# A graph network on one core: cells in 363 groups with two sums each, instead of 378 groups with one

**Profiler page.** The page is one execution under the profiler, slowest core; times in us unless marked ns, Lnnn a source line. Parts: engine busy times, 40 slices in busy tenths (PEclk is TensorE's granted clock), DMA queues, the critical chain, the costliest instruction groups (busy, mean ns, idle before and its releaser), DMA issues.

```text
span 6062.3 us, 155031 instructions
## 1 busy us (share of the span) xinstructions
PE 4265.3 (70%) x33941; PEld 3652.1 (60%) x33942; DVE 4251.6 (70%) x14043; ACT 2878.2 (47%) x10526; POOL 4108.3 (68%) x4203
## 2 busy tenths in 40 slices
PE   2543799999666666653333333899999879999997
PEld 1322799998655555643333333777777667777775
DVE  7999777777666666644434434888888768888886
ACT  0322688887333333332222222555555535555553
POOL 0476666665577777737777776777777747777774
PEclk9766555555566555565555555555555555555555
DMA  3433455554222222221111112111111211111113
GB/s 130 118 107 102 114 138 137 137 138 126 37 40 41 41 41 40 41 56 26 26 26 26 26 26 27 25 26 26 26 26 26 25 21 26 26 26 26 26 26 21
DMA packets 592846, 325.71 MB, mean 54 GB/s; under 512 B 220792, under 2 KB 528049, under 8 KB 592748
## 3 DMA queue, kind: packets, MB, share of 16 engines
q0 software_dynamic: 133952, 126.24, 12.2%
q1 hardware_dynamic: 444972, 189.53, 12.0%
q10 hardware_dynamic: 13824, 8.78, 0.5%
HBM read 241.98 MB, written 82.18 MB: 53 GB/s over the span
## 4 chain that ended last, share of the span: by engine, by line
POOL 31%; issue 26%; PE 13%; DVE 12%; SPq 10%; DMA 7%; ACT 1%; DVEq 1%; POOLq 0%; ACTq 0%
POOL xg L583 30%; SPq L660 8%; DMA xg<-conv_nodes,gidx 4%; PE PS L796 3%; DVE qT_all L1551 2%; PE PS L786 2%; DVE qT_all L1552 2%; PE PS L907 1%; PE PS L1013 1%; SPq L667 1%; PE PS L776 1%; PE PS L819 1%; DMA xg<-relation_nodes,gidx 1%; DMA big<-edges_by_source 1%; POOL edges_by_destination L560 1%
## 5 line engine op out<-in xcount | busy, mean ns | idle before, releaser
L583 POOL DMA_INDIRECT xg<-conv_nodes,gidx x1712 | 1621.1, 947 | 634.3 <-issue 470.1
L560 POOL DMA_INDIRECT edges_by_destination<-row,slot_i x810 | 884.1, 1092 | 601.5 <-ACT slot_i L1080 367.8
L583 POOL DMA_INDIRECT xg<-relation_nodes,gidx x832 | 785.2, 944 | 342.7 <-issue 246.6
L583 POOL DMA_INDIRECT xg<-source_part,gidx x832 | 810.3, 974 | 294.8 <-issue 252.3
L1857 DVE TENSOR_TENSOR OUT<-OUT,PS 128x65 f32 (+1 forms) x1664 | 370.1, 222 | 764.0 <-PE PS L1013 542.1
L1013 PE MATMUL PS<-xg,sort_b 128*128 128x64 f32 x1664 | 408.7, 427 | 642.3 <-DVE sort_b L2134 327.3
L796 PE MATMUL PS<-xg,sort_b 128*128 128x66 f32 x3424 | 832.2, 425 | 35.2 <-issue 31.4
L796 PEld LDWEIGHTS PS<-xg,sort_b 128*128 128x128 f32 x3424 | 767.6, 329 | 76.7 <-issue 59.1
L1013 PEld LDWEIGHTS PS<-xg,sort_b 128*128 128x128 f32 x1664 | 370.5, 328 | 681.1 <-issue 637.6
L907 PE MATMUL PS<-qT_all,xg 128*128 x3024 | 730.1, 423 | 41.0 <-DVE xg L1766 39.8
L907 PEld LDWEIGHTS PS<-qT_all,xg 128*128 128x128 f32 x3024 | 688.1, 333 | 58.9 <-issue 57.9
(11 more groups left out here) (361 smaller groups left out, 9419.9 us busy)
## 6 DMA issues: line engine op xcount, KB each, us to landing
big<-edges_by_source SPq DMA_DIRECT2D x1512, 64.0 KB
edges_by_source<-sort_a SPq DMA_DIRECT2D x125, 320.0 KB, 3.0
xg<-conv_nodes,gidx POOLq DMA_INDIRECT x1712
edges_by_destination<-feat SPq DMA_DIRECT2D x1, 15688.0 KB, 46.3
rows<-edges_by_destination SPq DMA_DIRECT2D x208, 74.0 KB
xg<-source_part,gidx POOLq DMA_INDIRECT x832
xg<-relation_nodes,gidx POOLq DMA_INDIRECT x832
edges_by_destination<-row,slot_i POOLq DMA_INDIRECT x810
```

The lines of the kernel that those rows point to most:

```text
L560: pool.indirect_dma_start(out=t_edge1[:, :], in_=row1[:, j, c * RF:(c + 1) * RF], in_offset=None, out_offset=bass.IndirectOffsetOnAxis(ap= ...
L583: pool.indirect_dma_start(out=xg[:, g.ring, j, cols], out_offset=None, in_=table[:, :], in_offset=bass.IndirectOffsetOnAxis(ap=gidx[:, g.r ...
```

**Timings so far.**

- median of 3 runs: 6059.74 us (6059.35 to 6069.95)
- profiled execution: 6064.16 us, span 6062.3 us
- groups of cells, first to last add (L1774): 643.8 to 1508.2 us
- busy between 900 and 1100 us, of 200: PE 192.19, DVE 154.20, ACT 172.16, POOL 136.99
- granted clock there: 0.50
- DMA share there: 0.53, 138 GB/s

**Reference program.**

```python
src = jnp.concatenate([_s, _d, _loop]); dst = jnp.concatenate([_d, _s, _loop])   # each edge has its reverse
norm = jnp.sqrt(jnp.sum(H * H, axis=1, keepdims=True))
Hn = H / jnp.maximum(norm, EPS)
scores = jnp.sum(Hn[row] * Hn[col], axis=1)
m = jax.ops.segment_max(scores, row, num_segments=num_nodes)
e = jnp.exp(scores - m[row])
s = jax.ops.segment_sum(e, row, num_segments=num_nodes)
out = jax.ops.segment_sum((e / s[row])[:, None] * H[col], row, num_segments=num_nodes)
...
x = _layernorm(x + _L0_gnn_ref(x, src, dst, 3125), axis=-1)
x = _layernorm(x + _L1_gnn_ref(x, edge_index, edge_attr_32, ...), axis=-1)      # message network with a GRU
x = _layernorm(x + _L2_gnn_ref(x, L2_gnn_W, edge_weight, src, dst, edge_type_8), axis=-1)
x = _layernorm(x + _L3_gnn_ref(x, edge_index, edge_weight1, ...), axis=-1)      # two attention convolutions
```

**Modification.** A group still has four tiles, but it is now two halves of two tiles. A row of cells is padded to a multiple of two tiles instead of four, so 363 groups are enough. TensorE closes one sum after two tiles and starts a second beside it in the same bank; VectorE reads two offsets and adds each half to its own block of OUT, the second add after the first is done. The offset tables have an entry per half. A round of ranking, packing and scattering stands beside nine groups instead of ten, so the loops are unrolled over 18 groups instead of 20, and the ring of loaded exponentials has nine slots instead of ten. 37 x 9 = 333 groups have a round beside them, then 30 have none (before: 370 and 8).

```diff
--- before.py
+++ after.py
@@ -75,12 +75,13 @@
 CENTRE = SIDE * SIDE // 2
 PADS = EC
 SIDE_PADS = PADS + NT * NT
-TAIL = SIDE_PADS + NT * (G - 1)
+TAIL = SIDE_PADS + NT * (LANES - 1)
 NO_KEY = (NT * SIDE - CENTRE) * BUCKET + PAD_KEY
 RANK_PARTS = 7
-CELL_ROUND = 10
+CELL_ROUND = 9
 CELL_UNROLL = 2 * CELL_ROUND
-NC = 378
+NC = 363
+CL = G // LANES
 ROUNDS_BESIDE = (1, 3, 5, 7, 8, 9, 11, 12, 13, 15, 16, 17, 19, 20, 21, 22)
 RANKS_BESIDE = {1: 1, 5: 1, **{m: sum(min(max(t // 2, 0), 10) == m - 8 for t in ROUNDS_BESIDE) for m in range(8, 19)}}
 EARLY = sum(RANKS_BESIDE.values())
@@ -95,8 +96,8 @@
 CHUNKS_BESIDE = [24, 8, 0, 8, 0, 8, 0, 9, 0, 9, 0, 10, 0, 11, 0, 11, 0, 11, 0, 11, 0, 5, 0]
 HOT = 90
 FILL = 16
-assert TAIL <= NC * G <= KEYS - -(-(EP * EC - EDGES) // P) and NODES < SIDE * P and EC % HOT == 0
-assert (EDGES + NT * NT * (P - 1)) // P + NT * (G - 1) <= NC * G
+assert TAIL <= KEYS and NC * G <= KEYS - -(-(EP * EC - EDGES) // P) and NODES < SIDE * P and EC % HOT == 0
+assert LANES == G // LANES and (EDGES + NT * NT * (P - 1)) // P + NT * (LANES - 1) <= NC * G
 assert NSLOT // P % FILL == 0 and NT * SIDE <= SIDE * SIDE and CENTRE * BUCKET == 1 << 24
 
 
@@ -208,9 +209,9 @@
         lo_s = sb("lo_s", [P, NC * G])
         lo_d = sb("lo_d", [P, NC * G])
         cell_i = lo_s[:, 0:NT * NT].bitcast(i32)
-        sum_at = tables[0:1, 0:NC].bitcast(i32)
-        block_of_s = tables[0:1, NC:2 * NC]
-        block_of_d = tables[0:1, 2 * NC:2 * NC + NC * G].rearrange("p (g j) -> p g j", j=G)
+        sum_at = tables[0:1, 0:NC * LANES].bitcast(i32)
+        block_of_s = tables[0:1, NC * LANES:2 * NC * LANES]
+        block_of_d = tables[0:1, 2 * NC * LANES:2 * NC * LANES + NC * G].rearrange("p (g j) -> p g j", j=CL)
         x_rows = qT_all[:, :].rearrange("p (t f) -> p t f", f=P)
         code_nodes = xT[0:1, 0:NC * G].bitcast(i32)
         code_blocks = xT[0:1, NC * G:2 * NC * G].bitcast(i32)
@@ -376,7 +377,8 @@
         passes = [None, Pass(1, None), Pass(2, None), Pass(3, 0), Pass(4, 1)]
 
         class Cells:
-            squares, sources, onehots, counts, weights, sum, acc = (Count(s, 0, NC) for s in CELL.values())
+            squares, sources, onehots, counts, weights, sum, acc = (
+                Count(s, 0, NC, LANES if n == "sums_added" else 1) for n, s in CELL.items())
 
 
         def pair(name):
@@ -904,8 +906,9 @@
                 wait_done(pe, Cells.acc, g, back=2)
                 pe.nop(nofuse=True)
                 for j in range(G):
-                    last = mm(banks(4 + g.par)[:, 0:NV], cellw[:, g.par, tile(j)],
-                              qT_all[:, ds(at_d[j], NV)], start=(j == 0), stop=(j == G - 1))
+                    lane = j // CL
+                    last = mm(banks(4 + g.par)[:, lane * NV:(lane + 1) * NV], cellw[:, g.par, tile(j)],
+                              qT_all[:, ds(at_d[j], NV)], start=(j % CL == 0), stop=(j % CL == CL - 1))
                 last.then_inc(Cells.sum.sem, 1)
 
             def step(at):
@@ -1600,11 +1603,11 @@
                 link(V.scalar_tensor_tensor(pads, tiles_, float(P), found, ALU.mult, ALU.subtract))
                 link(V.tensor_reduce(side[0][:, :], tiles_.rearrange("p (s d) -> p s d", d=NT), AX.X, ALU.add))
                 link(V.tensor_copy(side_i[:, :], side[0][:, :]))
-                link(V.tensor_scalar(side_i[:, :], side_i[:, :], G - 1, None, ALU.bitwise_and))
+                link(V.tensor_scalar(side_i[:, :], side_i[:, :], CL - 1, None, ALU.bitwise_and))
                 link(V.tensor_copy(side[0][:, :], side_i[:, :]))
-                link(V.tensor_scalar(side[0][:, :], side[0][:, :], -1.0, float(G), ALU.mult, ALU.add))
+                link(V.tensor_scalar(side[0][:, :], side[0][:, :], -1.0, float(CL), ALU.mult, ALU.add))
                 link(V.tensor_copy(side_i[:, :], side[0][:, :]))
-                link(V.tensor_scalar(side_i[:, :], side_i[:, :], G - 1, None, ALU.bitwise_and))
+                link(V.tensor_scalar(side_i[:, :], side_i[:, :], CL - 1, None, ALU.bitwise_and))
                 link(V.tensor_copy(side[0][:, :], side_i[:, :]))
 
 
@@ -1616,10 +1619,10 @@
                 V.memset(t[:, TAIL:KEYS], float(NO_KEY))
                 link(V.tensor_tensor(t[:, PADS:SIDE_PADS], pads, work, ALU.mult))
                 link(V.tensor_scalar(side[1][:, :], first_key, float((SIDE - 1) * BUCKET), None, ALU.add))
-                extra = t[:, SIDE_PADS:TAIL].rearrange("p (v c) -> p v c", c=G - 1)
-                link(V.tensor_tensor(extra, side[0][:, :].unsqueeze(2).broadcast_to([P, NT, G - 1]),
-                                     vrow[:, 0:G - 1].unsqueeze(1).broadcast_to([P, NT, G - 1]), ALU.is_gt))
-                link(V.tensor_tensor(extra, extra, side[1][:, :].unsqueeze(2).broadcast_to([P, NT, G - 1]), ALU.mult))
+                extra = t[:, SIDE_PADS:TAIL].rearrange("p (v c) -> p v c", c=CL - 1)
+                link(V.tensor_tensor(extra, side[0][:, :].unsqueeze(2).broadcast_to([P, NT, CL - 1]),
+                                     vrow[:, 0:CL - 1].unsqueeze(1).broadcast_to([P, NT, CL - 1]), ALU.is_gt))
+                link(V.tensor_tensor(extra, extra, side[1][:, :].unsqueeze(2).broadcast_to([P, NT, CL - 1]), ALU.mult))
                 V.tensor_scalar(t[:, PADS:TAIL], t[:, PADS:TAIL], float(NO_KEY), None, ALU.add)
 
 
@@ -1733,14 +1736,14 @@
                 link(V.tensor_scalar(row_i, row_i, CENTRE, None, ALU.bitwise_xor))
                 link(V.tensor_scalar(of_d, row_i, SIDE - 1, None, ALU.bitwise_and))
                 link(V.tensor_scalar(row_i, row_i, SIDE.bit_length() - 1, None, ALU.arith_shift_right))
-                of_d3 = of_d.rearrange("p (g j) -> p g j", j=G)
-                of_s = row_i.rearrange("p (g j) -> p g j", j=G)[:, :, 0]
-                V.tensor_scalar(code_nodes.rearrange("p (g j) -> p g j", j=G), of_d3, float(NT - 1), float(P), ALU.min, ALU.mult)
+                of_d3 = of_d.rearrange("p (g j) -> p g j", j=CL)
+                of_s = row_i.rearrange("p (g j) -> p g j", j=CL)[:, :, 0]
+                V.tensor_scalar(code_nodes.rearrange("p (g j) -> p g j", j=CL), of_d3, float(NT - 1), float(P), ALU.min, ALU.mult)
                 V.tensor_scalar(sum_at, of_s, float(NT - 1), float(NV), ALU.min, ALU.mult)
                 V.tensor_scalar(block_of_d, of_d3, float(NT - 1), float(NT * P * P * 4), ALU.min, ALU.mult)
                 link(V.tensor_scalar(block_of_s, of_s, float(NT - 1), float(P * P * 4), ALU.min, ALU.mult))
-                link(V.tensor_tensor(code_blocks.rearrange("p (g j) -> p g j", j=G), block_of_d,
-                                     block_of_s.unsqueeze(2).broadcast_to([1, NC, G]), ALU.add))
+                link(V.tensor_tensor(code_blocks.rearrange("p (g j) -> p g j", j=CL), block_of_d,
+                                     block_of_s.unsqueeze(2).broadcast_to([1, NC * LANES, CL]), ALU.add))
 
 
                 dve.wait_ge(s_tab[1], 25)
@@ -1767,11 +1770,15 @@
                         .then_inc(Cells.weights.sem, 1)
 
                 def add_cells(g):
-                    b = dve.value_load(sum_at[0:1, ds(g.k, 1)], min_val=0, max_val=(NT - 1) * NV)
+                    b = nc.values_load_multi_w_load_instructions(
+                        sum_at[0:1, ds(g.k * LANES, LANES)], engines=[mybir.EngineType.DVE], min_val=0, max_val=(NT - 1) * NV,
+                        skip_runtime_bounds_check_because="the offsets are clamped to the last block when they are written")[1]
                     wait_done(dve, Cells.sum, g)
-                    wait_done(dve, Cells.acc, g, back=1)
-                    o = OUT[:, ds(b, NV)]
-                    V.tensor_tensor(o, o, banks(4 + g.par)[:, 0:NV], ALU.add).then_inc(Cells.acc.sem, 1)
+                    for lane in range(LANES):
+                        if not (g.static and g.k + lane == 0):
+                            dve.wait_ge(Cells.acc.sem, g.k * LANES + lane)
+                        o = OUT[:, ds(b[lane], NV)]
+                        V.tensor_tensor(o, o, banks(4 + g.par)[:, lane * NV:(lane + 1) * NV], ALU.add).then_inc(Cells.acc.sem, 1)
 
                 def step(at):
                     if at(0):
@@ -1781,7 +1788,7 @@
                     if at(-1):
                         add_cells(at(-1))
                 cell_sweep(dve, step, rank_beside, CELL_ROUNDS)
-                dve.wait_ge(Cells.acc.sem, NC)
+                dve.wait_ge(Cells.acc.sem, NC * LANES)
                 link(V.tensor_scalar(stat[:, 0, :], outv[:, :, NV - 1], 1e-30, None, ALU.max))
                 link(V.reciprocal(stat[:, 1, :], stat[:, 0, :]))
 
```

**Estimate beforehand.** The prediction took SyncE's queue of loads and address reads to pace the groups: 363 x 2.31 = 839 us instead of 864, 25 to 26 us less, plus a little at the end, 28 us less: 6032 us, range 6019 to 6052.

**After the run.** The kernel now needs 0.52% less time.

The changed kernel takes 6031.4 us (median of 8 runs, 6024.91 to 6051.29), the kernel before 6060.84 us (8 runs beside them, 6059.35 to 6082.6). The ratio is 0.9948, 95% interval 0.9933 to 0.9962: 29 us less by the medians. The profiled execution took 6027.53 us, its span is 6025.7 us.

What follows compares the result with a forecast made beforehand.

Steps and rivals of the forecast that it cites:

- SyncE's queue sets the pace before: Group stage, 644 to 1508 us: SyncE's block loads and address reads pace the groups, 23.0 us per ten groups.
- A group costs 2.30 to 2.33 us with rounds of nine, 2.31 in the sum: SyncE, two reads per nine groups, the second of 16 addresses: at most 2.33, likely 2.30 us; 363 x 2.31 = 839 us.
- The second add fits VectorE's slack: VectorE, per group: 0.36 us added, 0.32 for add and offset, against 0.37 us of slack, so it hardly shows.
- The scatters keep up in shorter rounds: GpSimd waits 3.0 us a round for packed rows; a round shrinks by 2.3 us, so the scatters keep up.
- The saving reaches the end: After the cells nothing changes, so the 25 to 26 us saved in the groups reaches the kernel's end.
- A little more from the last 30 groups at TensorE's pace: Last 30 groups, without scatter rounds: some run at TensorE's 2.14 us, bringing the total saving to 28 us.
- The rival: Groups: VectorE, slack spent, becomes the pace at 2.42 us, 878 us in all, kernel 6074 us; chance of slower 0.06.

Runs made afterwards that it cites:

- run 20: Not a follow-up run: "run" is a verb here; after the last ranking step the changed kernel runs 20 groups 2.14 us apart.

**Why the prediction was right, with one term wrong.**

The prediction was 6032 us, within 6019 to 6052; the kernel takes 6031.4 us instead of 6060.84, ratio 0.9948 (0.9933 to 0.9962).

The main cause is that the same pace is run over fewer groups. The groups lasted 864.4 us for 378 and last 831.0 us for 363, 2.293 and 2.296 us each. With the change made but 378 groups kept, the kernel was level with the one before, ratio 1.0007 (0.9995 to 1.0019); taking the 15 groups away is worth the step from there to 0.9948, about 36 us (some 11 us either way).

- **SyncE's queue sets the pace before: right.** With the reads of block addresses cut from 20 to 4 values, loads unchanged, the kernel before ran at ratio 0.9904 and a group fell from 2.293 to 2.139 us, the pace of TensorE, which the prediction had read as 2.14 us from the end of the stage. After the change the queue sets it only in part: of the chain between 900 and 1350 us SyncE's loads and reads have 31.5%, where they had 71.0%, and TensorE has 44.8%.
- **A group costs 2.30 to 2.33 us with rounds of nine, 2.31 in the sum: near, slightly large.** Rounds of nine alone made it 2.318 us at unchanged total time (ratio 0.9997, 0.9983 to 1.0012), the changed kernel with 378 groups 2.307 us. The changed kernel itself ran at 2.296 us, so its groups lasted 831 us where the sum had 839.
- **The second add fits VectorE's slack: right, with no room to spare.** The prediction had 0.36 us of added work a group against 0.37 us of waiting for loads, 0.32 of it for the add. In the trace two adds hold VectorE 0.53 us where one held it 0.18, so the add is 0.35 us, and the sum 0.39 instead of 0.36, a little more than the slack. Leaving the second add out changed nothing (ratio 0.9949, 0.9932 to 0.9965, against 0.9948), while VectorE's wait for loads between 700 and 1350 us went from 10.4 back up to 91.1 us.
- **The scatters keep up in shorter rounds: right.** GpSimd's wait for packed rows between 700 and 1350 us fell from 88.4 to 22.5 us, and with rounds of nine alone to 27.9 us; it was not used up.
- **"The saving reaches the end": right.** 33.4 of the 36.6 us between the two profiled spans lie in the groups; after the last add the two kernels differ by 2.8 us (4554.1 and 4551.3 us).
- **A little more from the last 30 groups at TensorE's pace: wrong.** The prediction took 2 to 3 us more off for it. After the last ranking step the changed kernel does run 20 groups 2.14 us apart, on loads that had run ahead; then that lead is used up, VectorE waits for loads again, and the next 15 groups take 36.6 us, 2.44 each. Only the last seven are at TensorE's pace again. The last 30 groups together took 68.6 us, 2.29 each, no less than the mean, while in the kernel before the last 30 took 66.8 us, 2.23 each. So the end of the stage gave nothing.

VectorE's timeline in the changed kernel, from the last ranking step to the first new wait for loads (start us, us, instruction, wait before it):

```profile
1379.99 0.58 DVE L1781 TENSOR_TENSOR OUT<-OUT,PS 128x66 f32 x2
...
1422.60 0.58 DVE L1781 TENSOR_TENSOR OUT<-OUT,PS 128x66 f32 x2 [0.34 <-PE PS L910]
1424.50 0.69 DVE L1769 TENSOR_TENSOR xg<-PS,big 128x512 f32<-128x512 f32 x1 [1.31 <-DMA big<-edges_by_source]
```

That the total came within 1 us of the forecast is in part luck. The sum made the groups 8 us too long, and the 2 to 3 us for the end, which did not come, took back only a part of that: it forecast 28 us less where the profiled groups lost 33.4. The medians, though, are only 29 us apart, while the two profiled executions, 6064.16 and 6027.53 us, are 36.6 us apart.

The chain of the kernel before also agrees with a rule of the Trainium skill, "Perfetto Trace Analysis", section "What 'DMA-bound' means": a kernel can be bound by the sequencer of the engine that issues the DMAs, whose window in the profile is descriptor generation and not data movement. Here the cue was four issues of about 0.38 us a group on SyncE's queue, while the share of the DMA engines was only 0.53. Large descriptors, which the page advises for that case, were not tried.

The rival, that VectorE becomes the pace at 2.42 us a group, did not come, but VectorE was near to being the limit. The short reads (4 addresses instead of 20) took 57.9 us off the groups of the kernel before and only 15.2 us off those of the changed one: VectorE with TensorE behind it holds 2.25 us, 0.04 us below the pace that is measured. My estimate of VectorE's floor before those runs, 2.16 us from its steps added up, was too low. The timeline suggests why: groups without a ranking step wait for TensorE and give little time back; this was not tested by itself. With the second add left out as well, the groups lost another 21.5 us. The change spent nearly all of the room beneath SyncE's queue, and a faster queue is now worth about a quarter of what it was.

**What to carry to other kernels.**

Where one queue sets the pace per group, as here, work added to another engine cost nothing up to its wait for that queue, and the gain was about groups saved times the measured pace (34 us by that product, 36 by the two ratios). Compare the added time with that wait as a number, and price a dependent pair of small instructions by how long it holds the engine (0.35 us here), not by the duration of one (0.22 us). When engines with uneven steps are coupled through short buffers, don't take the mean of one engine's work as its floor: here it was 2.16 us and 2.25 us was measured, and in the timeline the light groups wait for the next engine. After such a change measure the old bottleneck again, since what it is worth can shrink even though the pace has not moved (57.9 and 15.2 us here). And look at how long a lead lasts before counting on it: here the loads that had run ahead carried only 20 of the last 42 groups.

**What the runs showed of the hardware.**

A read of 20 addresses into SyncE's registers held the queue for 1.20 us, one of 16 for 0.97 us and one of 4 for 0.30 us: about 0.056 us a value. Since the queue was the pace, reads of 4 instead of 20 were worth 57 us in the kernel before. The granted clock was 0.50, the lower of the two levels (1.2 GHz), in the middle of the cells in every trace, also where TensorE was busy for 200 of 200 us.

In VectorE's timeline of the changed kernel an instruction that waits for nothing starts before the one ahead of it has ended (1104.33 behind one of 0.69 us that began at 1103.72), while the second add of a pair, which waits for the first, starts 0.36 us after it (0.58 less 0.22 us), past its end. The same shows where no offset is read in between: a ranking step that waits for the one before it starts 0.30 us after it (1103.29 to 1103.59), which lasted 0.19 us. The Trainium skill, "VectorE: DVE Perf Modes", section "The DRAIN you can't avoid", says that a semaphore between chained instructions costs nothing extra, because the next one waits for the pipe in any case. The timeline does not agree for these small instructions; which part of the adds' 0.35 us is the wait and which the second offset was not isolated.

Four paces stand within a tenth of each other in this stage: 2.29 to 2.32 us a group with SyncE's full reads, 2.25 us with two adds once the reads are short, 2.19 us with one add, and TensorE alone at 2.14 us. I had expected only the first and the last.
